# Latent attention: the four blocks' maxima turned in one product and spread over four rows of q by VectorE, and other products moved between the score pairs

### Which function is being tuned?

```python
q = (x @ Wq + bq).reshape(B, S, H, Dh)
latent = x @ Wl + bl
k = (latent @ Wk + bk).reshape(B, S, H, Dh)
v = (latent @ Wv + bv).reshape(B, S, H, Dh)
scores = jnp.einsum('bihd,bjhd->bhij', q, k) * SCALE
attn = jax.nn.softmax(scores, axis=-1)
out = jnp.einsum('bhij,bjhd->bihd', attn, v).reshape(B, S, D)
out = out @ Wo + bo
```

### Which lines change?

A product of the maxima [128 x 4] with the identity leaves four rows in PSUM, row b with the maxima of block b. VectorE multiplies them, repeated over the four blocks, with a mask that keeps block b in row b, and writes four rows of q; k gets four rows of ones instead of one. ScalarE's copy is gone, and VectorE's product stands ahead of the maxima of its step. One half of a weighing is put in each step instead of two in every second, `sums` and `output` move from the end of their steps to a place before the last pair of score products, and ScalarE's four exponentials come one after the other.

```diff
@@ -1443,7 +1443,7 @@
 
 
     HG = 4
-    MAX_ROWS = 1
+    MAX_ROWS = 4
 
     def __init__(self, nc, ctx, d):
         def sb(name, shape, dt=F32):
@@ -1458,6 +1458,7 @@
         self.vh = sb("vh", [P, HG, TB, 32])
         self.ones_row = sb("ones_row", [P, 1])
         self.bo_row = sb("bo_row", [1, TB, P])
+        self.own_block = sb("own_block", [TB, TB, P])
         self.sum_rows = sb("sum_rows", [P, P])
         self.counted = {n: nc.alloc_semaphore(name="la_" + n) for n in (
             "zeroed", "parts0", "parts1", "vh_ready", "scores_done", "max_done", "max_turned", "max_rows", "turned", "exp_done",
@@ -1538,12 +1539,18 @@
         for u in range(HG):
             at = 16 * (u // 2) + DH
             pool.memset(la.vh[:, u, :, at:at + DH], 1.0).then_inc(values_set, 1)
-        pool.wait_ge(set_up, 2)
-        pool.affine_select(out=la.ones_row[:], in_=la.ones_row[:], compare_op=ALU.is_equal, fill=0.0, base=-3 * F,
+        pool.memset(la.own_block[:], 1.0).then_inc(set_up, 1)
+        pool.wait_ge(set_up, 3)
+        pool.affine_select(out=la.own_block[:], in_=la.own_block[:], compare_op=ALU.is_equal, fill=0.0, base=0,
+                           pattern=[[1, TB], [0, P]], channel_multiplier=-1).then_inc(set_up, 1)
+        pool.affine_select(out=la.ones_row[:], in_=la.ones_row[:], compare_op=ALU.is_ge, fill=0.0, base=-3 * F,
                            pattern=[[0, 1]], channel_multiplier=1).then_inc(set_up, 1)
-        pool.wait_ge(set_up, 3)
+        pool.wait_ge(set_up, 5)
+        pool.affine_select(out=la.ones_row[:], in_=la.ones_row[:], compare_op=ALU.is_ge, fill=0.0, base=3 * F + la.MAX_ROWS - 1,
+                           pattern=[[0, 1]], channel_multiplier=-1).then_inc(set_up, 1)
+        pool.wait_ge(set_up, 6)
         pool.tensor_copy(la.k_parts[:], la.ones_row[:].unsqueeze(2).to_broadcast([P, 2, S])).then_inc(set_up, 1)
-        made = 4
+        made = 7
         for out in range(4):
             cols = la.sum_rows[:, 32 * out:32 * out + 32].rearrange("p (h j) -> p h j", h=2)
             for i in range(2):
@@ -1772,6 +1779,12 @@
 
             @block.vector
             def _(dve):
+                def max_row(m, r, u):
+                    dve.wait_ge(max_turned, m + 2)
+                    dve.tensor_tensor(q_parts[MAX:MAX + TB, r, u, :].rearrange("p (b q) -> p b q", b=TB),
+                                      max_ps[0:TB, 0:P].unsqueeze(1).to_broadcast([TB, TB, P]), la.own_block[:],
+                                      ALU.mult).then_inc(max_rows, 1)
+
                 def maxima(m, u, between=None):
                     s = u % 2
                     for b in range(TB):
@@ -1796,6 +1809,8 @@
                 def step(b, g, u):
                     it = b * GROUPS + g
                     n = it * HG + u
+                    if exists(n + 1):
+                        max_row(n + 1, g % 2 if u < HG - 1 else 1 - g % 2, (u + 1) % HG)
                     between = (lambda i: invert(it - 1, i)) if u == 3 and group(it - 1) else None
                     if exists(n + 2):
                         maxima(n + 2, (u + 2) % HG, between)
@@ -1821,10 +1836,6 @@
                             act.wait_ge(weighed, 2 * TB * (pair - 1) + 1)
                         act.activation(probsT[:, u, c, :], turned_ps[:, c % 2, :], ACT.Exp).then_inc(exp_done, 1)
 
-                def max_row(m, r, u):
-                    act.wait_ge(max_turned, m + 2)
-                    act.copy(q_parts[MAX:MAX + 1, r, u, :], max_ps[0:1, :]).then_inc(max_rows, 1)
-
                 def keep_out(it):
                     act.wait_ge(weighed, TB * HG * (it + 1) + 1)
                     act.wait_ge(sum_done, it + 1)
@@ -1835,15 +1846,9 @@
                     it = b * GROUPS + g
                     n = it * HG + u
                     if exists(n):
-                        exponentials(n, b, g, u, (0, 1))
-                    if exists(n + 1):
-                        max_row(n + 1, g % 2 if u < HG - 1 else 1 - g % 2, (u + 1) % HG)
-                    if exists(n):
-                        exponentials(n, b, g, u, (2,))
+                        exponentials(n, b, g, u, range(TB))
                     if u == 1 and group(it - 1):
                         keep_out(it - 1)
-                    if exists(n):
-                        exponentials(n, b, g, u, (3,))
 
                 all_steps(act, step)
 
@@ -1861,10 +1866,7 @@
                 def turn_maxima(m, u):
                     pe.wait_ge(max_done, TB * (m + 1) + 1)
                     pe.wait_ge(max_rows, m + 1)
-                    for b in range(TB):
-                        op = pe.matmul(max_ps[0:1, b * P:(b + 1) * P], neg_max[:, u % 2, b:b + 1], core.ident[:],
-                                       start=True, stop=True)
-                    op.then_inc(max_turned, 1)
+                    pe.matmul(max_ps[0:TB, 0:P], neg_max[:, u % 2, :], core.ident[:], start=True, stop=True).then_inc(max_turned, 1)
 
                 def scores_by_keys(m, g, u, c):
                     r = g % 2
@@ -1910,20 +1912,21 @@
                     it = b * GROUPS + g
                     n = it * HG + u
                     ahead = (b, g, u + 2) if u < 2 else (b, g + 1, u - 2) if g < GROUPS - 1 else (b + 1, 0, u - 2)
-                    last = (it, u - 2) if u >= 2 else (it - 1, u + 2)
+                    half = u % 2
+                    last = (it, 0) if u >= 2 else (it - 1, 2)
                     for c in range(TB):
                         if exists(n):
                             scores_by_keys(n, g, u, c)
                         if exists(n + 2):
                             scores(n + 2, *ahead, c)
-                        if u % 2 == 0 and c % 2 == 1 and exists(n - 2):
-                            weigh(n - 2, *last, c // 2)
+                        if c == 1 and exists(n - 2 - half):
+                            weigh(n - 2 - half, *last, half)
+                        if c == 2 and u == 2 and group(it - 1):
+                            sums(it - 1)
+                        if c == 2 and u == 1 and group(it - 2):
+                            output(*((b, g - 2) if g >= 2 else (b - 1, g + 2)))
                         if c == 0 and exists(n + 1):
                             turn_maxima(n + 1, (u + 1) % HG)
-                    if u == 2 and group(it - 1):
-                        sums(it - 1)
-                    if u == 1 and group(it - 2):
-                        output(*((b, g - 2) if g >= 2 else (b - 1, g + 2)))
 
                 all_steps(pe, step)
```

### What did one profiled run look like?

One profiled execution on the slowest core, in us unless ns is written; L12 is line 12 of the kernel. 1 busy time (PEld: TensorE's weight loads), 2 busy tenths in 40 slices (PEclk: granted clock), 3 DMA queues, 4 the chain that ended last, 5 costly groups with the idle time before them and its releaser, 6 DMA issues. The chain is left out here.

```text
span 3329.0 us, 50341 instructions
## 1 busy us (share of the span) xinstructions
PE 2756.3 (83%) x13411; PEld 1640.6 (49%) x13412; DVE 2585.6 (78%) x3168; ACT 2044.0 (61%) x4073; POOL 1461.7 (44%) x1329
## 2 busy tenths in 40 slices
PE   4688888888888888888888669945999999998998
PEld 3354544454544545454545456632444444445984
DVE  5899999999999999999999535666566656664546
ACT  2588888888888888888888624413555555553321
POOL 2455555555555555555555300442222222221176
PEclk9899899989899999999998789957999999999999
DMA  6000000000000000000000031243011101111552
GB/s 244 18 25 23 23 23 24 24 24 24 24 24 24 24 24 24 24 24 24 24 24 23 14 111 49 78 116 110 25 32 30 30 27 32 30 28 52 157 163 69
DMA packets 195749, 156.93 MB, mean 47 GB/s; under 512 B 27484, under 2 KB 169554, under 8 KB 194258
## 3 DMA queue, kind: packets, MB, share of 16 engines
q1 hardware_dynamic: 183378, 130.78, 12.7%
q0 software_dynamic: 12288, 25.19, 2.7%
HBM read 80.37 MB, written 58.72 MB: 42 GB/s over the span
## 5 line engine op out<-in xcount | busy, mean ns | idle before, releaser
L1153 DVE COPY_PREDICATED cw_table_ps<-cw_masks,cw_table_ps 128x1024 f32<-128x1024 int16 (+5 forms) x384 | 540.7, 1408 | 51.3 <-DVE cw_table_ps L1153 1.7
L1353 PE MATMUL cw_scores_ps<-cw_kT,cw_qT 128*128 128x512 f32 x1024 | 553.3, 668 | 24.6 <-ACT cw_kT L1220 16.9
L1779 DVE TENSOR_REDUCE la_neg_max<-la_scores_ps 128x1 f32<-128x512 f32 x512 | 339.1, 679 | 271.1 <-PE la_scores_ps L1858 268.8
L1822 ACT ACTIVATE la_probsT<-la_turned_ps 128x512 f32<-128x512 f32 x512 | 294.4, 598 | 325.8 <-PE la_turned_ps L1875 324.2
L1372 PE MATMUL cw_turn_ps<-ident,cw_probs 128*128 128x128 f32 x2048 | 319.0, 306 | 180.8 <-ACT cw_probs L1280 113.3
L1234 ACT COPY cw_logits<-cw_scores_ps 128x1024 f32<-128x1024 f32 x256 | 258.9, 1011 | 294.2 <-PE cw_scores_ps L1353 294.2
L1372 PEld LDWEIGHTS cw_turn_ps<-ident,cw_probs 128*128 128x128 f32 x2048 | 254.7, 156 | 321.1 <-issue 161.7
L1280 ACT ACTIVATE cw_probs<-cw_logits,cw_neg_max 128x512 f32<-128x512 f32 x512 | 364.1, 727 | 12.4 <-DVE cw_neg_max L1160 9.2
L1060 POOL CAST cw_shift_f<-cw_shift 128x1280 bf16<-128x1280 int16 x64 | 80.0, 1250 | 588.8 <-DVE cw_masks L1137 588.8
L1353 PEld LDWEIGHTS cw_scores_ps<-cw_kT,cw_qT 128*128 128x128 f32 x1024 | 200.3, 216 | 188.8 <-issue 154.3
L1160 DVE TENSOR_REDUCE cw_neg_max<-cw_logits 128x4 f32<-128x2048 f32 x128 | 290.4, 2269 | 0.0
(11 more groups left out here) (244 smaller groups left out, 5573.3 us busy)
## 6 DMA issues: line engine op xcount, KB each, us to landing
cw_x_batch<-xn_T SPq DMA_DIRECT2D x64, 256.0 KB, 2.4
expert_x<-attn_out SPq DMA_DIRECT2D x6, 2048.0 KB, 30.3
ex_x_in<-expert_x SPq DMA_DIRECT2D x48, 256.0 KB, 3.2
expert_y<-ex_y_out SPq DMA_DIRECT2D x48, 256.0 KB, 2.2
cw_wout<-Wout_dram SPq DMA_DIRECT2D x256, 32.0 KB
la_k_parts<-latent_k SPq DMA_DIRECT2D x96, 64.0 KB
la_q_parts<-latent_q SPq DMA_DIRECT2D x384, 16.0 KB
expert_x<-attn_out SPq DMA_DIRECT2D x5, 1024.0 KB, 10.6
```

What stands on the lines that cost most here:

```text
L1153: dve.copy_predicated(rows[:, :, far + 1:H1][:, :, ::-1], masks[:, i, :, far + 1:H1][:, :, ::-1], rows[:, :, 1:H1 - far][:, :, ::-1]).then ...
L1353: op = pe.matmul(scores_ps[:, h, :], qT[:, k, b * P:(b + 1) * P], kT[:, h], start=True, stop=True)
L1779: dve.tensor_reduce(neg_max[:, s, b:b + 1], scores_ps[:, b % 2, :], AX.X, ALU.max, negate=True).then_inc(max_done, 1)
L1822: act.activation(probsT[:, u, c, :], turned_ps[:, c % 2, :], ACT.Exp).then_inc(exp_done, 1)
```

### How fast was the old version?

| | before |
|---|---|
| median of 3 runs | 3335.2 us |
| profiled execution, its own time | 3330.7 us |
| span of the profile | 3329.0 us |
| TensorE busy over the span | 2756.3 us (83%) |
| VectorE busy | 2585.6 us (78%) |
| ScalarE busy | 2044.0 us (61%) |
| GpSimd busy | 1461.7 us (44%) |
| first and last start of the unit products (`scores`, `scores_by_keys`) | 2322.9 and 3035.4 us |
| granted TensorE clock from 2400 to 3000 us | 0.96 |

### What was predicted before the run?

TensorE, busy 669 of 712 us, was taken to bound the latent attention. Steps of 3.85 + 4.8 + 4.8 + 7.2 = 20.7 us, 1.5 us less an iteration, save 48 us over 32: 3287 us, range 3245 to 3325 us.

### What happened to the run time?

Run time went down by 0.84%.

| | before | after |
|---|---|---|
| median | 3335.2 us | 3305.8 us (4 runs, 3303.7 to 3310.3) |
| span of the profile | 3329.0 us | 3303.9 us |
| latent attention, first to last `scores_by_keys` | 2330.8 to 3035.4 us | 2331.7 to 3011.4 us |
| iteration of four units, mean of 30 | 22.25 us | 21.46 us |
| iteration without disturbance | 21.2 us | 19.9 us |

The ratio is 0.9916, with a 95% interval of 0.9899 to 0.9933: 29.5 us faster. All 25.1 us by which the two profiled spans differ lie in the stage. An iteration is measured from one turn of the maxima to the fourth after it; every fourth one is 1.2 to 1.4 us longer, as it also has the bias of the output and the addition to x.

A forecast was written before the change was run, and what follows sets the result against it.

The forecast's parts named there:

- TensorE bounds the stage before: Latent attention: TensorE busy 669 of 712 us, VectorE 440, ScalarE 377, with short waits for the other two.
- The turn gives back 0.77 us a unit: TensorE's turning of the maxima, 1.03 us for eight instructions, keeps a quarter; 99 us in all if nothing held it.
- VectorE's new product takes 0.68 us: VectorE gains a product over 512 columns a unit, priced at 0.68 us from a row at 128 partitions.
- VectorE and TensorE now wait for each other in a closed loop: VectorE waits for the turned maxima before taking the next ones; its loop is 3.85 us a unit.
- Steps of 3.85, 4.8, 4.8 and 7.2 us, together 20.7: Iteration of four units: plain loop 3.85 us, two steps with output or sums 4.8 each, step with reciprocals 7.2.
- The clock was no term of the sum: TensorE's granted clock: 20.7 us an iteration summed without it; a drop from 0.96 stood only in the 3348 us case.
- The way to the other side: Closed loop takes latencies in full, TensorE idles, clock drops: iteration 22.6 us, 3348 us; chance of slower 0.09.
- Spreading the weighings: TensorE's two weighing halves of 1.07 us spread evenly, taking the pile of work out of the even steps.

### Why was the prediction right in direction and too high on the gain?

The main cause: the change is worth about 42 us at full clock and loses part of that again to TensorE's clock. The turning of the maxima holds TensorE 0.66 us less in each of the four steps of an iteration. At full clock the three steps without reciprocals become 2.1 us shorter together (15.95 to 13.84 us), and the step with reciprocals, in which VectorE has one product more and waits for nothing but the turn (0.47 us), becomes 0.8 us longer (5.30 to 6.10 us); 1.3 us an iteration are left, 32 times. With small unread products in TensorE's waits, which hold the granted clock of the stage at 1.00, the kernel before took 3312.7 us and the changed one 3270.8 us, 41.9 us less. They ran on different chips; against the kernel before on their own chip they are 17.2 and 65.6 us faster, which would make it 48 us, and each of these two has an interval of about 5.5 us either way. Without the unread products the changed kernel took 3305.8 us at a clock of 0.91, so the clock costs it 35 us, and the kernel before, at 0.96, about 17 us. What is left of 42 us is 42 - 35 + 17 = 24 us; the traces differ by 25.1 us and the medians by 29.5 us.

- **TensorE bounds the stage before: right.** It was busy 669 of 712 us. But I read the mean iteration of 22.2 us as a matter of work and waits alone; 0.7 us of it was the clock. With the waits filled it is 21.55 us in the mean, 21.2 us undisturbed.
- **The turn gives back 0.77 us a unit, 99 us if nothing holds it: too high.** From the start of the turn to TensorE's next product went 0.97 us before (2520.76 to 2521.73) and 0.31 us after (2509.73 to 2510.04), so 0.66 us a unit, 84 us. The prediction rightly did not count it whole.
- **VectorE's new product takes 0.68 us: right.** It took 0.683 us on 4 partitions.
- **VectorE and TensorE now wait for each other in a closed loop: right in kind.** VectorE waited 34 us for the turn between 2400 and 2960 us. With VectorE's product moved behind the first maximum the kernel took 3284.6 us, 21 us less, its undisturbed iteration 19.4 instead of 19.9 us.
- **Steps of 3.85, 4.8, 4.8 and 7.2 us, together 20.7: two terms mis-sized, with opposite signs in the parts.** At full clock they are 4.18, 4.85, 4.81 and 6.10, together 19.9 us. The two steps with outputs or sums were within 0.05 us, and VectorE does wait 0.63 to 0.67 us for the last scores there. The step with reciprocals was too dear: a pair of maximum and reciprocal starts every 1.40 us (2517.14 and 2518.54), and two maxima with nothing between them start 0.61 us apart, so a reciprocal adds 0.79 us and not the 0.945 us of its row. Only three of the four lie in this step; the fourth falls into the next one and lengthens it, 4.18 instead of 3.85 us.
- **The clock was no term of the sum: this step failed.** I named a falling clock only as the way to 3348 us. It came in part: 21.46 us a mean iteration where the same kernel at full clock has 20.25, 1.2 us more. The sum set 20.7 us, which has no clock loss in it, against 22.2 us, which has 0.7 us of it. The predicted 20.7 us was 0.45 us above the mean at full clock, so a loop priced too high covered part of the missing clock loss, and 48 us were forecast where 29.5 us were measured. That 3305.8 us still lies within 3245 to 3325 us is in part luck: the two errors have opposite signs.
- **The way to the other side was real, for half of the change.** With the changed turn but the old order the kernel took 3367.3 us, 30.9 us more than before, at a clock of 0.86. With its waits filled it took 3302.4 us at a clock of 1.00. So the closed loop in itself doesn't lose; the waits that it gives TensorE pull the clock down.
- **Spreading the weighings: no term of its own, yet the half that protects the gain.** The new order without the changed turn took 3309.4 us, 27.0 us less than before, and all of that is the clock, which rose to 1.00 while the undisturbed iteration stayed at 21.2 us. At full clock the turn saves 0.3 us an iteration with the old order (21.55 to 21.24) and 1.3 us with the new one (21.52 to 20.25). In the old order both weighing halves stand in the even steps, and those take 4.98 and 5.62 us instead of 4.18 and 4.81; VectorE, which now waits for the turn in every step, can no longer work ahead in them: with the waits filled it waits 116 us for the turn between 2400 and 2960 us in the old order and 36 us in the new one. Only the step u = 1 is longer in the new order, 4.85 instead of 4.29 us.

The clock by the rows: TensorE waits 0.35 to 0.9 us, several times in a step with reciprocals, and in one such step the granted clock falls from 1.00 to 0.50, 2.4 to 1.2 GHz, within the last of these waits; the half weighing behind it takes 1.93 instead of 1.07 us. In the Trainium skill, "TensorE: Matmul & The Clock Gate", section "A second HAM failure mode: psum-queue depth-cycling", tells of a kernel whose short idle times between groups of matmuls make the clock go to and fro between its two levels. By that the changed kernel would pay again in many iterations, and the trace agrees: behind the first two, 6 of 29 iterations keep a clock of 1.00 and take 19.9 us, and the others take 21.1 to 23.6 us.

Where the waits stand tells more than their sum over the stage. Between 2400 and 2960 us TensorE waited 42.5 us in the kernel with the new order alone, whose clock was 1.00, and 33.2 us in the kernel before, with 0.96. These are the stretches of both, the new order alone first (us, PE, PEld, DVE, ACT, POOL, clock, DMA):

```profile
2400.00:2960.00 560.00, 517.49 (x2772) 252.77 (x2772) 365.00 (x528) 311.33 (x547) 157.50 (x235) 1.00 0.11 31
```

```profile
2400.00:2960.00 560.00, 526.83 (x2674) 246.95 (x2667) 348.76 (x508) 297.03 (x526) 151.36 (x226) 0.96 0.11 30
```

But of the 24 half-clock stretches that begin in the changed kernel's stage, every one begins in the 0.8 us ahead of the turn that follows VectorE's reciprocals or in the 1.4 us behind it, and so do the 13 of the kernel before. The waits that stand close together there, from the turn before the reciprocals to the turn behind them, order all kernels as the clock of the stage does (medians):

| kernel | TensorE's waits there | granted clock |
|---|---|---|
| changed turn, old order | 2.8 us | 0.86 |
| changed kernel | 1.9 us | 0.91 |
| the same, VectorE's product behind the first maximum | 1.5 us | 0.93 |
| before | 1.3 us | 0.96 |
| new order alone | 0.9 us | 1.00 |
| the three with filled waits | 0.3 to 0.6 us | 1.00 |

This is an order read from the traces. The new order alone comes nearest to a test of it, as it leaves the work and the undisturbed iteration of 21.2 us as they were; no run changed one wait and nothing else. Open too is why the same waits bring the clock down in some iterations and not in others.

### What carries over to other kernels?

Where TensorE is nearly the bound, work taken from it can come back as waits, and the waits as a halved clock: compare iterations at a granted clock of 1.00 with iterations at 1.00, and give the clock its own term in the sum. Before a queue is tied into a loop with another (here VectorE's product ahead of its maxima), spread TensorE's long products evenly over the steps; at full clock the changed turn alone saves 0.3 us an iteration here (10 us in 32), the new order alone 0.03 us (1 us), and both together 1.3 us (42 us). Unread products sized to the waits are a cheap probe of what the clock costs, and here also a gain.

### What did the runs show of the hardware that I had not expected?

- TensorE doing more unread work made the kernel faster: six products of 128 columns in an iteration, 3305.8 to 3270.8 us, clock 0.91 to 1.00. No single wait of TensorE was longer than 0.91 us between 2400 and 2960 us, and the clock fell to half all the same, behind the steps where several stand close together.
- A reciprocal of 128 x 128 that has a duration of 0.94 us in the rows adds 0.79 us between maxima; consecutive VectorE instructions overlap in the record by 0.08 us at each boundary.
- A VectorE product over 512 columns takes 0.683 us on 4 partitions and 0.680 us on 128.
